# Four attentions of a language-model tower: 32-column and 32-row strips in matmuls, and unread matmuls placed before TensorE's waits

**Profiler page.** One profiled execution on the slowest core, in us unless ns is written; L12 is line 12 of the kernel. 1 busy time (PEld: TensorE's weight loads), 2 busy tenths in 40 slices (PEclk: granted clock), 3 DMA queues, 4 the chain that ended last, 5 costly groups with the idle time before them and its releaser, 6 DMA issues. The chain is left out here.

```text
span 8594.6 us, 107373 instructions
## 1 busy us (share of the span) xinstructions
PE 5297.2 (62%) x36392; PEld 4048.2 (47%) x36459; DVE 4716.8 (55%) x11971; ACT 2088.1 (24%) x4914; POOL 1379.9 (16%) x1403
## 2 busy tenths in 40 slices
PE   5777777768322220277777636888875656656585
PEld 3666666656211110145455435566564544445453
DVE  2556665562599999866666634344442333333545
ACT  1333333322000000033333212122123233332221
POOL 0000000016400000011111155111133000000155
PEclk9777777767655555577777668888867555555587
DMA  2000000005200000000000036000034111121144
GB/s 100 0 0 0 0 0 0 0 2 174 74 1 1 1 4 3 1 0 0 0 0 0 0 113 195 6 0 0 0 109 129 45 54 59 46 68 46 30 157 132
DMA packets 228098, 332.80 MB, mean 39 GB/s; under 512 B 33559, under 2 KB 145119, under 8 KB 226143
## 3 DMA queue, kind: packets, MB, share of 16 engines
q1 hardware_dynamic: 165727, 227.49, 8.7%
q0 software_dynamic: 28672, 58.78, 2.3%
q10 hardware_dynamic: 33408, 42.48, 1.4%
HBM read 197.00 MB, written 131.63 MB: 38 GB/s over the span
## 5 line engine op out<-in xcount | busy, mean ns | idle before, releaser
L509 POOL DMA_INDIRECT moe_ygot<-slot_y,moe_slot x448 | 427.3, 954 | 434.7 <-DMA slot_y<-moe_ybuf 231.3
L499 POOL DMA_INDIRECT slot_x<-moe_xn,moe_slot x448 | 433.6, 968 | 236.2 <-issue 135.2
L587 PE MATMUL bank<-moe_xT,moe_wbuf 128*128 128x256 f32 (+1 forms) x1296 | 442.2, 476 | 0.8 <-issue 0.6
L1081 PE MATMUL bank<-nys_yt,nys_um 128*128 128x128 f32 (+1 forms) x3072 | 394.9, 295 | 77.4 <-DVE nys_um L1291 77.4
L1081 PEld LDWEIGHTS bank<-nys_yt,nys_um 128*128 128x128 f32 x3072 | 389.9, 211 | 83.5 <-DVE nys_um L1291 83.5
L595 PEld LDWEIGHTS bank<-moe_wbuf,moe_hid 128*128 128x128 f32 x2960 | 366.4, 192 | 50.4 <-issue 43.1
L595 PE MATMUL bank<-moe_wbuf,moe_hid 128*128 128x128 f32 x2960 | 367.5, 275 | 0.0
L171 PE MATMUL bank<-const_ident 128*128 128x1 bf16 x353 | 65.0, 184 | 452.1 <-DVE lsk_hot L1511 247.4
L1291 DVE SCALAR_TENSOR_TENSOR nys_um<-nys_yt,nys_two 64x256 f32<-64x256 f32 x768 | 322.4, 420 | 38.2 <-ACT nys_yt L1162 17.1
L1878 DVE TENSOR_TENSOR lsa_hot<-lsa_ramp,lsa_places 128x512 bf16<-128x512 bf16 x520 | 325.0, 686 | 2.4
L833 DVE COPY moe_ybuf<-bank 128x256 f32<-128x256 f32 (+1 forms) x232 | 123.1, 531 | 364.1 <-PE bank L595 364.0
(11 more groups left out here) (453 smaller groups left out, 12942.4 us busy)
## 6 DMA issues: line engine op xcount, KB each, us to landing
e_dram<-rel_e_out SPq DMA_DIRECT2D x64, 640.0 KB
rel_e_in<-e_dram SPq DMA_DIRECT2D x256, 128.0 KB
moe_wbuf<-in_moe_pack SPq DMA_DIRECT2D x94, 256.0 KB
moe_wbuf<-in_moe_pack SPq DMA_DIRECT2D x46, 514.0 KB
moe_xbuf<-slot_x SPq DMA_DIRECT2D x92, 256.0 KB
slot_y<-moe_ybuf ACTq DMA_DIRECT2D x92, 256.0 KB
moe_xbuf<-slot_x SPq DMA_DIRECT2D x140, 128.0 KB
slot_y<-moe_ybuf ACTq DMA_DIRECT2D x140, 128.0 KB
```

The source lines that it names most:

```text
L499: nc.gpsimd.indirect_dma_start(out=s.xs[p][0:BLOCKS[p][1] * B, :], out_offset=bass.IndirectOffsetOnAxis(ap=slot[:, p, t:t + 1], axis=0), i ...
L509: nc.gpsimd.indirect_dma_start(out=ygot[:, n % Y_GOT, :], out_offset=None, in_=s.ys[p][0:BLOCKS[p][1] * B, :], in_offset=bass.IndirectOffs ...
L587: t.matmul(s.ps[LANES[k % len(LANES)]][:, 0:B], wbuf[:, g % W_BUFS, c * P:(c + 1) * P], xT[:, g % 2, 0:B], start=True, stop=True).then_inc ...
L1081: mm = t.matmul(s.ps[1 + b][:, k * 2 * M:k * 2 * M + width * M], um[:, b * K + k, :, :].rearrange("p h m -> p (h m)"), yt[:, b * K + k, 0: ...
```

**Timings so far.**

- median of three runs (lowest to highest): 8617.28 us (8598.88 to 8664.02)
- profiled execution, its own time: 8596.47 us
- profiled execution, its span: 8594.6 us
- mean granted TensorE clock: 0.683 of full speed
- TensorE matmul / weight load / VectorE / ScalarE / GpSimd busy: 62% / 47% / 55% / 24% / 16%
- one group of four sequences: Nyström: 102.4 us (L1003 at 998.85 and at 1101.23)
- one group: retention: 51.2 us (L2202 at 5501.38 and at 5552.60)
- Nyström: TensorE's idle time before L171 that ends with L1257: 139.2 us
- Nyström: 256 transposes L1036 and 512 matmuls L1045 behind it, busy: 57.6 and 101.4 us
- Nyström: idle before the transposes L1070: 60.2 us
- retention: 128 records 128x128 of L2102 / of L2061, busy: 33.2 / 18.0 us
- retention: idle before L2097, before L2102, before L2054: 39.9 / 11.0 / 16.0 us
- relative: idle before L2365, L2396, L2408, L2449, L2456: 53.0 / 175.1 / 143.1 / 39.7 / 61.0 us

**Reference program.**

```python
# layer 0, Nystrom: a pseudo-inverse of kernel_2 by six Newton steps
Ak = swap(A) / (n1 * ninf)
for _ in range(6): Ak = Ak @ (2.0 * I - A @ Ak)
attn = kernel_1 @ (pinv @ (kernel_3 @ v))
...
# layer 1, LSH: probs of one token's neighbours in sorted order, times their values
probs = exp(dots - dots_lse);  bo = einsum('bnij,bnje->bnie', probs, bv)
...
# layer 2, retention, 8 heads of 16, complex q, k, v
scores = einsum('bhse,bhte->bhst', q, k) * decay_mask(s)
y = einsum('bhst,bhte->bhse', scores, v).real
yn = group_norm(y) * gn_scale + gn_bias
g = (x @ w1).real
out = ((g * sigmoid(g) * yn) @ w2).real
...
# layer 3, relative positions
logits = einsum('bhdi,bhdj->bhij', q, k) + einsum('bhdi,dij->bhij', q, rpe_k) + einsum('bhdi,dij->bhij', k, rpe_q)
attn = softmax(logits)
out = group_norm(einsum('bhij,bhdj->bhdi', attn, v) + einsum('bhij,dij->bhdi', attn, rpe_v))
```

**Patch.** Four things are done. (1) The values matmuls of LSH, retention and relative positions, each with a stationary operand of 128 columns, become four matmuls of 32 columns each, placed on the four column strips of TensorE. (2) Retention's scores: q is stored once (qT) instead of in four copies with the other heads' rows zeroed (qm), and a matmul of 128 rows and 512 columns becomes four matmuls of one strip of 32 rows and 128 columns each; a bank then holds one strip's heads, and strips are issued in pairs that alternate. ScalarE writes two tiles of q where it wrote eight, and VectorE's decay multiply reads the new order. (3) `keep_busy` is called before waits of the other three attentions: 22 and 8 matmuls a group in Nyström, 8 in retention, and in relative positions 7, 3 x 3, 2 x 9, 14, 6, 5 and 10. (4) A wait for the first part of a result is added ahead of three of these calls (shifted1, eT_ready and e_copied).

```diff
--- before.py
+++ after.py
@@ -26,6 +26,7 @@
 HEADS = 8
 DH = P // HEADS
 VOCAB = 44
+STRIPS = [slice(32 * c, 32 * c + 32) for c in range(4)]
 LN_EPS = 1e-5
 
 
@@ -1030,6 +1031,8 @@
                                  start=True, stop=True).then_inc(logits1, 1)
 
 
+                    eng.wait_ge(shifted1, i * G + 1)
+                    keep_busy(nc, s, 1, 22)
                     eng.wait_ge(am_ready, i * 2 + 2)
                     carry_wait(nc, s, 5)
                     for k in range(R):
@@ -1064,6 +1067,8 @@
                             mm = t.transpose(s.ps[1 + b][:, k * P:(k + 1) * P],
                                              e1[:, b, k, :, :].rearrange("p h m -> p (h m)"), s.ident[:, :])
                         mm.then_inc(e_turned, 1)
+                    eng.wait_ge(eT_ready, i * 2 * G + 1)
+                    keep_busy(nc, s, 1 + E1_ORDER[0], 8)
                     eng.wait_ge(t_copied, i + 1)
                     for b in range(G):
                         for k in range(K):
@@ -1767,7 +1772,9 @@
                         for n, b, tile, k in heads(u):
                             head = 4 * tile + k // 2
                             at = ((b % 2) * HEADS + head) * V
-                            mm = t.matmul(s.ps[6][:, at:at + V], pT[:, u % 2, n, :], va[:, b, head, :], start=True, stop=True)
+                            for strip in STRIPS:
+                                mm = t.matmul(s.ps[6][strip, at:at + V], pT[:, u % 2, n, strip], va[:, b, head, :],
+                                              start=True, stop=True, tile_position=(0, strip.start))
                         mm.then_inc(pv_done, 1)
 
                     window(0)
@@ -1982,9 +1989,8 @@
         decay = q.sb("decay", [P, HEADS, P])
         gn_scale = q.sb("gn_scale", [P, P])
         gn_bias = q.sb("gn_bias", [P, P])
-        qm = q.sb("qm", [P, 2, HALF, N])
+        qT = q.sb("qT", [P, 2, N])
         kT = q.sb("kT", [P, 2, 2, N])
-        slot = q.sb("slot", [P, HALF])
         vv = q.sb("vv", [P, G, HEADS, 2, DH])
         sT = q.sb("sT", [P, 2, 2, 2, HALF, P])
         sig = q.sb("sig", [P, N])
@@ -2031,7 +2037,7 @@
             @block.tensor
             def _(eng):
                 t = nc.tensor
-                eng.wait_ge(weights, 10)
+                eng.wait_ge(weights, 9)
 
                 def project(i):
 
@@ -2065,21 +2071,29 @@
                     def scores(b):
 
                         cols = slice(b * P, (b + 1) * P)
-                        for tile in range(2):
-                            for part in range(2):
-                                n = 2 * tile + part
-                                if b >= 1:
-                                    eng.wait_ge(decayed, i * UNITS + 4 * (b - 1) + n + 1)
-                                t.matmul(s.ps[SCORE_BANKS[n]][:, :], kT[:, part, tile, cols], qm[:, tile, :, cols],
-                                         start=True, stop=True).then_inc(scored, 1)
+                        for pair in ((0, 1), (2, 3)):
+                            if b >= 1:
+                                eng.wait_ge(decayed, i * UNITS + 4 * (b - 1) + pair[1] + 1)
+                            for tile in range(2):
+                                for part in range(2):
+                                    at = (2 * tile + part) * P
+                                    for r in pair:
+                                        rows = slice(32 * r, 32 * r + 32)
+                                        mm = t.matmul(s.ps[SCORE_BANKS[r]][:, at:at + P], kT[rows, part, tile, cols],
+                                                      qT[rows, tile, cols], start=True, stop=True)
+                                        if tile and part:
+                                            mm.then_inc(scored, 1)
 
                     def values(b):
                         eng.wait_ge(decayed, i * UNITS + 4 * b + 4)
                         for head in range(HEADS):
                             at = (b * HEADS + head) * DH
                             for part in range(2):
-                                mm = t.matmul(s.ps[2][:, at:at + DH], sT[:, b % 2, head // HALF, part, head % HALF, :],
-                                              vv[:, b, head, part, :], start=part == 0, stop=part == 1)
+                                for strip in STRIPS:
+                                    mm = t.matmul(s.ps[2][strip, at:at + DH],
+                                                  sT[:, b % 2, head // HALF, part, head % HALF, strip],
+                                                  vv[:, b, head, part, :], start=part == 0, stop=part == 1,
+                                                  tile_position=(0, strip.start))
                         mm.then_inc(y_part, 1)
 
                     eng.wait_ge(act_copied, i * 6 + 6)
@@ -2092,6 +2106,7 @@
                             f.pe(eng, i + 1)
                         values(b)
                     project(i + 1)
+                    keep_busy(nc, s, 7, 8)
                     eng.wait_ge(z_ready, i + 1)
                     for b in range(G):
                         mm = t.transpose(s.ps[7][:, b * P:(b + 1) * P], sig[:, b * P:(b + 1) * P], s.ident[:, :])
@@ -2116,12 +2131,7 @@
                         for tile in range(2):
                             eng.wait_ge(projected, i * 6 + 2 * n + tile + 1)
                             bank = s.ps[1 + 2 * n + tile][:, :]
-                            if n:
-                                last = act(kT[:, n - 1, tile, :], bank, ACT.Copy)
-                            else:
-                                for r in range(HALF):
-                                    last = act(qm[:, tile, r, :], bank, ACT.Copy, scale=slot[:, r:r + 1])
-                            last.then_inc(act_copied, 1)
+                            act(kT[:, n - 1, tile, :] if n else qT[:, tile, :], bank, ACT.Copy).then_inc(act_copied, 1)
 
                 f.act(eng, 0)
                 copy_qk(0)
@@ -2151,8 +2161,6 @@
                         v.scalar_tensor_tensor(wide[:, n, :, to, :], bc(src, [P, HEADS, DH]), sign,
                                                bc(m, [P, HEADS, DH]), ALU.mult, ALU.mult).then_inc(weights, 1)
                 v.tensor_copy(w_re[:, :, :], w_raw[:, :, :, 0]).then_inc(weights, 1)
-                pairs = s.ident[:, :].rearrange("p (k c) -> p k c", k=HALF)
-                v.tensor_reduce(slot[:, :], pairs, AX, ALU.max).then_inc(weights, 1)
                 f.dve(eng, 0)
                 with eng.Fori(0, s.groups) as i:
                     c = Chain(eng, own, i, 6)
@@ -2165,9 +2173,10 @@
                         b, r = divmod(u, 4)
                         eng.wait_ge(scored, i * UNITS + u + 1)
                         eng.wait_ge(y_part, i * G + max(b - 1, 0))
-                        tile, part = divmod(r, 2)
-                        v.tensor_tensor(sT[:, b % 2, tile, part, :, :], s.ps[SCORE_BANKS[r]][:, :].rearrange("p (k t) -> p k t", k=HALF),
-                                        decay[:, HALF * tile:HALF * (tile + 1), :], ALU.mult).then_inc(decayed, 1)
+                        by_tile = decay[:, :, :].rearrange("p (w k) t -> p w k t", w=2)[:, :, r, :]
+                        v.tensor_tensor(sT[:, b % 2, :, :, r, :],
+                                        s.ps[SCORE_BANKS[r]][:, :].rearrange("p (w c t) -> p w c t", w=2, c=2),
+                                        bc(by_tile.unsqueeze(2), [P, 2, 2, P]), ALU.mult).then_inc(decayed, 1)
                         if u == 7:
                             f.dve(eng, i + 1)
                         if u == 3:
@@ -2359,6 +2368,7 @@
                 project(0)
                 pool_stats(0)
                 with eng.Fori(0, s.groups) as i:
+                    keep_busy(nc, s, 3, 7)
                     eng.wait_ge(normed, i * T + T)
                     eng.wait_ge(h_added, i)
                     for b in range(G):
@@ -2388,6 +2398,7 @@
 
                     def contents(b):
                         if b >= 1:
+                            keep_busy(nc, s, 4, 3)
                             eng.wait_ge(summed, i * 16 + 4 * b)
                         cols = slice(b * P, (b + 1) * P)
                         for tile in range(2):
@@ -2399,6 +2410,8 @@
                                     mm.then_inc(content_done, 1)
 
                     def turn_probs(b):
+                        if b < 2:
+                            keep_busy(nc, s, 4, 9)
                         eng.wait_ge(exp_done, i * G + b + 1)
                         for k in range(2):
 
@@ -2411,6 +2424,8 @@
 
                     for b in range(G):
                         distances(b)
+                    eng.wait_ge(e_copied, i * 16 + 12)
+                    keep_busy(nc, s, 4, 14)
                     eng.wait_ge(e_copied, i * 16 + 16)
                     contents(0)
                     contents(1)
@@ -2421,8 +2436,9 @@
 
                     eng.wait_ge(probT_ready, i * 8 + 8)
```

(8 more changed lines are left out.)

**Outcome.**

| | before | after |
|---|---|---|
| median (four runs each) | 8624.03 us | 8199.96 us |
| lowest to highest | 8598.88 to 8664.02 us | 8176.29 to 8210.82 us |
| profiled execution: its own time / span | 8596.47 / 8594.6 us | 8210.82 / 8209.1 us |
| mean granted TensorE clock | 0.683 | 0.721 |

The account below looks back on a forecast made before the run. TensorE was taken to bound retention and share the bound with VectorE in the other attentions. Values 85 + 90 + 40, scores 80 - 25, unread matmuls 35 + 30 - 15 sum to 320 us: 8300 us, range 8150 to 8470.

Parts of the forecast that it names:

- What a strip costs: Values of three attentions: a strip record costs 20 ns, four 80, against whole records of 129, 216 and 173 ns.
- Values: Values matmuls in column strips: counted 85 us for retention, 90 for relative positions, 40 for LSH.
- Scores: Retention's scores in row strips: about 77 ns a record, 2.4 us instead of 3.7, saving 80 us in all.
- VectorE's decay: In retention, it catches up once a group and gives back about 1.5 us, 25 us in all.
- Unread matmuls: Filling waits at 350 ns each: Nyström gains 35 us, retention 30 at L2102 and L2054, relative positions -15.
- nine of them ahead of the turns of probabilities: In relative positions, they delay the chain by 1.5 to 3 us a group; counted -15 us there.
- The path to a slower kernel: Clock stays low, about 100 unread matmuls a group overrun waits by 10 us: about 8750 us; slower by over 1% 0.05.

**Why the forecast held, and where its parts were off.**

**Main cause.** The kernel became 5.0% faster because the values matmuls of three attentions were cut into four column strips that are issued in turn, so that TensorE works on them side by side. With that part alone the program took 8226.1 us, a ratio to before of 0.9556 (0.9523 to 0.9589); with everything the ratio was 0.950 (0.9474 to 0.9526). The same strip instructions ordered strip by strip took retention from 634 back to 830 us and relative positions from 1298 to 1411, where they had been 806 and 1413 before: in these two the order carries the gain, and not the smaller weight load. In LSH, 1294 us before and 1241 after, it went back to 1257 only: strip by strip its values were busy for 128 us, whole ones for 178, so there the cut pays in either order, and in turn more (66).

**What a strip costs.** The forecast priced a strip record at 20 ns, from the strip matmuls that the kernel already had. That was too dear. Two blocks of whole values before, in relative positions (64 records) and in retention (32; the counts in the lines take in neighbours at the edges), by stretch (start and end, us, then busy time of TensorE, its weight load, VectorE, ScalarE, GpSimd, granted clock, DMA):

```profile
6940.39:6954.20 13.81, 13.81 (x65) 13.81 (x66) 0.21 (x1) 0.00 (x0) 0.00 (x0) 0.50 0.00 1
...
5513.72:5517.36 3.64, 3.64 (x34) 3.64 (x33) 2.27 (x13) 0.00 (x0) 1.01 (x1) 1.00 0.00 0
```

And two blocks of retention's values after, of 128 and 256 records:

```profile
5635.00:5636.20 1.20, 1.20 (x130) 1.17 (x128) 1.20 (x4) 0.00 (x0) 0.00 (x0) 1.00 0.00 0
...
5645.87:5649.50 3.63, 3.62 (x257) 3.51 (x256) 0.34 (x1) 0.60 (x1) 0.00 (x0) 0.50 0.00 0
```

A whole record costs 114 ns at a granted clock of 1.00 (2.4 GHz; 3.64 us for 32) and 216 at 0.50 (1.2 GHz; 13.81 for 64). Four strip records in turn cost 4 x 1.20 / 128 = 38 ns at 1.00 and 4 x 3.63 / 256 = 57 at 0.50. So strips gain at either clock, by about 3 and by 3.8 times. One strip behind itself cost 51.9 ns at 0.50 in relative positions, four of them 208, nearly as much as a whole record. The single records of the two traces show the same: at 0.50 one strip behind itself starts every 53 ns; in turn, the four records of one product start 6 to 7 ns apart, and the next four 53 ns after the first. The matmuls that gave the 20 ns stayed at 82.6 us / 4096 in the changed kernel; they differ in their stationary operand, whose elements lie apart, but what makes them dearer was not tried.

The Trainium skill says of array tiles, on the page "TensorEngine Tiling (Array Packing)", section "Key Properties", that different tiles load weights and multiply in parallel. The change of order, 5.14 us against 13.28 for the same 256 records, agrees. The Trainium skill's page "TensorE: Matmul & The Clock Gate", Part 3, section "The mechanism", says that a weight load overlaps running matmuls only where the row group differs. These strips all use the same 128 rows and differ in columns alone, and yet a record, a weight load with its matmul, took 14.2 ns in turn and 51.9 behind itself: here the measurement differs from the page and decides. Whether loads, multiplications or both overlap is not told apart by these rates.

**Values, term by term.** The forecast took 85 us for retention, 90 for relative positions and 40 for LSH, 215 together. With value strips alone the three stages lost 164, 149 and 65 us, 378 together. The mechanism was right; the sizes were too small, because a strip record cost 9 to 14 ns in turn and not 20. In LSH, that about half of the saved busy time (112 us) lies on the path was sound. In relative positions the forecast counted 90 of 139 us in case strips doubled in price at the lower clock; they cost half as much again. Identical code spread over 32 us in that stage, so its 149 is 117 to 149.

**Scores.** This step failed. The forecast took 80 us for row strips of retention's scores, less 25 for VectorE's decay. With whole scores, value strips and the unread matmuls the stage took 606 us, with score strips 634. Without unread matmuls it was 642 against 631. So, by one trace each, the score strips gave 11 us or cost 28, and did not give the 55 forecast. A strip record took 83 ns, near the 77 assumed, and the scores' busy time fell from 232 to 171 us, so the price per record was about right; what was missed is what goes with them in the rest of the stage. Its mean granted clock fell from 0.94 to 0.74 (0.88 to 0.77 without unread matmuls), the values strips behind them rose from 9.7 to 13.7 ns a record, and other matmuls slowed too (the projections of 256 columns took 56 us for 38): TensorE's busy time in the stage was 520 us for 523, so nothing of the saving was left. The 28 us are idle time. TensorE's waits for VectorE in the stage (us in total, times, longest), two with score strips, then one with whole scores:

```profile
PE bank L2112 <- DVE ret_sig L2206: 36.7, 15, 2.7
PE bank L2082 <- DVE ret_sT L2177: 18.0, 18, 2.5
```

```profile
PE bank L2106 <- DVE ret_sig L2206: 24.6, 15, 2.7
```

With whole scores TensorE never waited for the decay multiplies (ret_sT); with strips it lost 18 us to them and 12 more before the transposes of ret_sig; its other waits kept their length. Without unread matmuls the strips did save 45 us of busy time (476 for 521), but the decay wait was 43 us, where the forecast had 25. VectorE became the pace once a group, as the forecast said; its decay multiplies and TensorE's last block of scores in a group, from the timeline of the changed kernel (idle time in brackets, with what ended it):

```profile
5640.41 3.90 DVE L2177 TENSOR_TENSOR ret_sT<-bank,ret_decay 128x512 f32<-128x512 f32 x6
5641.74 0.97 PEld L2082 LDWEIGHTS bank<-ret_qT,ret_kT 32*128 32x128 f32 x16 [2.58 <-DVE ret_sT L2177]
5641.74 3.15 PE L2082 MATMUL bank<-ret_qT,ret_kT 32*128 32x128 f32 x32 [2.48 <-DVE ret_sT L2177]
```

TensorE waits 2.48 us for decay multiplies that VectorE reaches only after the next group's normalization. With four more unread matmuls per sequence the clock rose to 0.83 and the stage took 641 us. So, between whole scores and strips, the saving went into records that ran slower at the lower clock, and the longer waits for VectorE made the loss; whether these waits are longer because of the clock was not separated.

**With whole values the score strips are worse.** Retention with score strips and whole values took 891 us, 85 more than before. A whole record cost 211 ns there, for 129 before.

**Unread matmuls.** The forecast took 35 us for Nyström, 30 for retention and -15 for relative positions. Nyström gained 37 (1627.5 to 1590.6), 49 and 51 in two other kernels with both blocks: the 16 transposes behind the wait took 1.92 us instead of 3.60, the first eight matmul records after them 1.16 instead of 1.79. The 22 alone gained 20. The 8 alone lost 16: TensorE was busy 30 us longer (1281 for 1252) and waited 23 us longer for nys_um, against 39 us less for nys_yt. In retention they gave 36 us with whole scores and nothing with strips, so the forecast's 30 is not in the measured result. In relative positions taking them all away left the stage at 1296 us (1298 with them) although the clock fell from 0.77 to 0.57, and with value strips alone, also without them, it took 1264. TensorE's longest waits there are on VectorE and ScalarE: without them 135 us ended with rel_probT, 91 with rel_prob and 57 with rel_attT of VectorE, 90 with ScalarE's rel_e_out. The forecast feared that nine of them ahead of the turns of probabilities would delay the chain by 1.5 to 3 us a group; without these the stage took 1308 us, so no delay shows beyond the stage's spread of 32.

**Why the sum held.** The forecast took 320 us off and came to 8300; measured were 424 us, and 8200. Values were too small by 163 us, scores too large by 44 to 83, and retention's unread matmuls by 30; the errors cancelled in part. That the program would be clearly faster followed from the mechanism, since value strips alone brought 4.4%; that the sum came within about 100 us is in part luck. The range, 8150 to 8470, held the time. The path to a slower kernel, unread matmuls that overrun their waits at a low clock, did not come about: in Nyström 22 took 4.92 us at a granted clock of 1.00, where the forecast counted 7.7.

**What to carry to other kernels.**

A matmul with 128 stationary columns and few moving ones (here 16 or 17) is worth cutting into four strips of 32 columns; issue the four strips of one product behind each other, not one strip for all products first. Price the parts of a change together: here strips made the scores cheaper, but the clock fell with them and VectorE's decay became a wait, so a part can gain alone and lose beside another. Look at what ends the waits before adding unread matmuls: here they paid in Nyström, where TensorE's own work behind the wait became faster, and not in relative positions, where most idle time ended with VectorE or ScalarE; a higher mean clock is not a gain by itself.

**What the runs showed of the hardware.**

- Column strips that share all their rows overlap: 256 records took 5.14 us in turn and 13.28 strip by strip, both at a granted clock of 0.50.
- A strip record of 16 moving columns, in turn with the other strips, cost 9.4 ns at a granted clock of 1.00. The Trainium skill, on the page "TensorE: Matmul & The Clock Gate", section "Wait — 56ns, not 53.3ns?", gives about 25 ns as the least from one matmul's start to the next; alternating strips went well below that here; one strip behind itself did not (0.82 us for 32 records, 26 ns, in LSH at 1.00).
- A busy TensorE is no fast one: whole values records, back to back, ran for 13.60 us without a pause at 0.50, and in another stretch of 5.56 us the granted clock fell from 1.00 to 0.50 (0.64 on average) while TensorE was busy throughout.
- Nyström's 22 unread matmuls ended 2.97 us before the transposes, and these still ran at a granted clock of 1.00; before, after 8.70 us of idle time, they ran at 0.50.
